# Second layer's input normalised in both of a token's possible forms ahead of the last routing mask

**Trace summary.** One profiled execution on the slowest core, in us unless ns is written; L12 is line 12 of the kernel. 1 busy time (PEld: TensorE's weight loads), 2 busy tenths in 40 slices (PEclk: granted clock), 3 DMA queues, 4 the chain that ended last, 5 costly groups with the idle time before them and its releaser, 6 DMA issues.

```text
span 586.0 us, 9941 instructions; the slowest of 8 cores (578.1 to 586.0 us)
## 1 busy us (share of the span) xinstructions
PE 477.9 (82%) x3133; PEld 149.9 (26%) x3133; DVE 462.2 (79%) x772; ACT 352.3 (60%) x690; POOL 180.8 (31%) x319
## 2 busy tenths in 40 slices
PE   5988689889898989997888789888889854788686
PEld 2322122222222222323212212221222620112233
DVE  6687598898889889895989898999992557892476
ACT  2126478678778868774777668677778120578111
POOL 7162036315332630443054226300215230000013
PEclk8999899899999999997999889999998995699998
DMA  1324300320121023011211310320000004000000
GB/s 36 86 48 130 76 24 14 69 58 3 30 65 45 3 65 74 2 31 44 65 40 34 67 40 2 73 47 4 1 3 3 1 13 92 13 3 2 1 1 18
DMA packets 24914, 20.85 MB, mean 36 GB/s; under 512 B 7512, under 2 KB 22432, under 8 KB 24864
## 3 DMA queue, kind: packets, MB, share of 16 engines
q1 hardware_dynamic: 24864, 20.23, 14.9%
HBM read 4.43 MB, written 0.26 MB: 8 GB/s over the span
## 4 chain that ended last, share of the span: by engine, by line
PE 41%; SPq 17%; DVE 15%; issue 11%; ACT 6%; DMA 6%; POOLq 3%; POOL 1%; DVEq 0%; ACTq 0%
PE ps_pv L942 15%; SPq L636 9%; PE ps_ring L922 9%; DVE negmax L1114 8%; SPq L650 5%; ACT prob L770 5%; DMA qkx<-negT 5%; PE ps_s L926 3%; PE ps_ring L983 3%; PE ps_pv L864 2%; PE ps_ring L858 2%; POOLq L506 1%; DVE pv_turned L1152 1%; PE ps_ring L1024 1%; SPq L639 1%
## 5 line engine op out<-in xcount | busy, mean ns | idle before, releaser
L1114 DVE TENSOR_REDUCE negmax<-ps_s 128x2 f32<-128x1024 f32 x288 | 343.2, 1208 | 50.2 <-PE ps_s L926 48.0
L770 ACT ACTIVATE prob<-ps_ring 128x512 f32<-128x512 f32 x576 | 304.9, 599 | 102.4 <-PE ps_ring L922 99.9
L922 PE MATMUL ps_ring<-qkx 64*128 64x512 bf16 x576 | 180.0, 393 | 52.4 <-DMA qkx<-negT 28.3
L926 PE MATMUL ps_s<-qkx 64*128 64x512 bf16 x576 | 179.1, 402 | 15.3 <-DMA qkx<-zeros 8.1
L942 PE MATMUL ps_pv<-prob,vx 128*32 128x512 f32 (+1 forms) x1264 | 162.3, 587 | 9.9 <-ACT prob L770 4.7
L922 PEld LDWEIGHTS ps_ring<-qkx 64*128 64x128 bf16 x576 | 39.7, 94 | 222.1 <-issue 99.1
L481 POOL TENSOR_TENSOR negparts<-negmax,one 128x16 bf16<-128x16 f32 x36 | 7.8, 216 | 201.6 <-DVE negmax L1114 201.6
L864 PE MATMUL ps_pv<-zeros,identb 128*128 128x512 bf16 x168 | 45.3, 404 | 12.3 <-POOL identb L668 2.6
L1152 DVE STREAM_TRANSPOSE pv_turned<-ps_pv 128x512 f32<-128x512 f32 x36 | 25.5, 709 | 28.7 <-PE ps_pv L942 28.7
L926 PEld LDWEIGHTS ps_s<-qkx 64*128 64x128 bf16 x576 | 36.8, 94 | 26.9 <-DVE negmax L1114 13.8
L942 PEld LDWEIGHTS ps_pv<-prob,vx 128*32 128x32 f32 x1264 | 26.2, 110 | 65.8 <-issue 36.9
(11 more groups left out here) (197 smaller groups left out, 396.2 us busy)
## 6 DMA issues: line engine op xcount, KB each, us to landing
qkx<-parts SPq DMA_DIRECT2D x216, 64.0 KB, 2.0
qkx<-negT SPq DMA_DIRECT2D x144, 3.0 KB
x_before<-in_x SPq DMA_DIRECT2D x8, 256.0 KB, 3.0
w_sb<-in_w SPq DMA_DIRECT2D x2, 512.0 KB
qkx<-zeros SPq DMA_DIRECT2D x28, 32.0 KB, 1.9
out<-prob SPq DMA_DIRECT2D x2, 128.0 KB, 1.7
raw<-in_wd SPq DMA_DIRECT2D x1, 176.0 KB, 2.4
wv<-in_wv SPq DMA_DIRECT2D x2, 64.0 KB, 3.1
```

What stands on the lines that cost most here:

```text
L770: sc.activation(prob[:, b % P_RING, hh, :], ps_side[bank], ACT.Exp).then_inc(copied[bank], 1)
L922: te.matmul(ps_side[bank], kx[slot][rows, h2, P * kt:P * (kt + 1)], qx[slot][rows, h2, :], start=True, stop=True).then_inc(filled[bank], 1)
L926: last = te.matmul(out, q, k, start=True, stop=True)
L1114: ve.tensor_reduce(negmax[:, unit % 2, u + 1 - PAIR:u + 1], ps_s[pair_place(unit, u)][:], X, ALU.max, negate=True).then_inc(max_done, 1)
```

**Timings so far.**

- median of 3 runs: 584.81 us
- profiled execution: 587.76 us
- its span, slowest core (core 5): 586.0 us
- spans of the 8 cores: 578.1 to 586.0 us
- busy in the span: TensorE matmul / VectorE / ScalarE / GpSimd: 477.9 / 462.2 / 352.3 / 180.8 us
- DMA, hardware queue's share of 16 engines: 14.9%

**Reference program.**

```python
x = L0_attn_x                                   # 8 sequences x 512 tokens x 128
x = x + _L0_attn_ref(_layernorm(x), ...)        # 16 heads of 8
x = x + _L0_ffn_ref(_layernorm(x), ...)         # 8 experts, below
x = x + _L1_attn_ref(_layernorm(x), ...)        # q, k, v, out with biases
x = x + _L1_ffn_ref(_layernorm(x), ...)         # gated, blockwise FP4

# _L0_ffn_ref, over the 4096 tokens of all sequences in order
idx  = argmax(x @ Wr + br);  mask = one_hot(idx, E)
pos  = cumsum(mask, axis=0) * mask
mask = mask * (pos < 512)                       # an expert takes its first tokens only
out  = sum(mask) * gate * (expert idx of gate * x)
```

**Modification.** Ahead of the last routing: the own tokens' positions within their sequence minus the capacity are computed once (`own`, giving `short`); the last two expert output tiles move to unit 5; the sum `routed + x1_own` (`x2a`) is formed, normalised and turned in unit 6 (`xT_taken`). The turned normalised x1 of the own sequence is kept in `xT_last` when unit 0 is routed. The tally of earlier sequences is rounded after unit 6, and the last mask is added to it on TensorE. When the last mask is there, `count` compares per expert, `spread` broadcasts the result over all partitions with one matmul, and a predicated copy overwrites `xT_last` by `xT_taken` where the token is taken. k, q, v read `xT_last`. `taken` and `x2` follow behind them.

For unit 7, the residual is added to the projection by four identity matmuls, statistics and centring read PSUM, and rstd is applied to the logits instead of the normalised tokens. The biases of k and q are added by one-row matmuls into the same banks. q and k of units 0 and LAST are split by ScalarE and VectorE in turn (`rest`, `second`, `third`) from PSUM. The zero rows of LAST are loaded during unit 7, the order of its row loads changes, and warm matmuls are moved, 24 of them now behind `taken` and two more per pair in LAST's first 26 steps.

```diff
-FIRST_ROW_ORDER = (0, 3, 5, 1, 4, 2)
+FIRST_ROW_ORDER = (0, 3, 1, 4, 5, 2)
+LAST_ROW_ORDER = (0, 1, 3, 4, 2, 5)
-YSTEP = (U * 4 + 6, U * 4 + 43, (LAST - 1) * U + 101, (LAST - 1) * U + 101)
+YSTEP = (U * 4 + 6, U * 4 + 43, U * 5 + 22, U * 5 + 58)
+EXPERTS += [(140, ("own",)), (U * 6 + 4, ("x2a",)), (U * 6 + 46, ("stats", 1)), (U * 6 + 50, ("ln", 1)),
+            (U * 6 + 58, ("xT", 1))]
 PREPARE_LAST = [
-    (-60, ("count",)), (-59, ("x2",)), (-43, ("stats", 1)), (-42, ("ln", 1)), (-38, ("xT", 1)), (-36, ("k",)),
-    (-35, ("q",)), (-34, ("qsplit",)), (-34, ("ksplit",)), (-31, ("v",)), (-30, ("xb",)),
-] + [(-33, ("rows", g)) for g in range(G)]
+PREPARE_LAST = [(START[LAST - 1] + U + 2 - START[LAST], ("zeros",)), (-60, ("count",)), (-58, ("spread",)), (-36, ("k",)),
+                (-35, ("q",)), (-34, ("v",)), (-33, ("taken",))]
+PREPARE_LAST += [(-34, (kind, j)) for kind, j in (("rest", "k"), ("rest", "q"), ("second", "k"), ("second", "q"),
+                                                 ("third", "k"), ("third", "q"))]
+PREPARE_LAST += [(-31, ("rows", g)) for g in range(G)] + [(-30, ("xb",))]
 WARM = {
-    LAST: [(-59, ("warm", 7, "count")), (-43, ("warm", 5, "stats1")), (-39, ("warm", 4, "rstd1")),
+    LAST: [(-59, ("warm", 1, "last")), (-57, ("warm", 2, "kept")), (-32, ("warm", 24, "kept")),
...
-                    warm = 2 if unit == OWN and u < LAG else 0
+                    warm = 2 if unit in (OWN, LAST) and u < LAG else 0
...
+                        if whole:                      # TensorE, proj of unit 7
+                            pe.wait_ge(xb_ready, unit + 1)
+                            for t in range(NT):
+                                te.matmul(ps[:, P * t:P * (t + 1)], ident[:], xb[unit % 2][:, t, :], start=(t == 0),
+                                          stop=False)
...
+                        for j, name in ((1, "k"), (0, "q")):      # TensorE, count
+                            wait_side_free(step, (name,), unit, biases_only=True)
+                            te.matmul(ps_side[BANK[(name,), unit]], bqk[0:1, j, :], ones_row[0:1, :], start=True,
+                                      stop=False)
                         pe.wait_ge(tally_ready, 1)
+                        for of in range(NT):
+                            te.matmul(ps[0:E, 0:1], tallyb[:, of, :], onesb[:, 0:1], start=(of == 0), stop=False)
+                        pe.wait_ge(last_ready, 1)
+                        for of in range(NT):
+                            last = te.matmul(ps[0:E, 0:1], last_maskb[:, of, :], earlierb[:], start=False,
+                                             stop=(of == NT - 1))
+                    if kind == "spread":
+                        wait_copied(pe, ("count",), unit)
+                        te.matmul(ps[:], onesb[0:E, :], kept[0:E, :], start=True, stop=True).then_inc(ps_filled, 1)
...
+                        if unit == LAST - 1:           # VectorE, logits
+                            dve.wait_ge(rstd_ready[2], unit + 1)
+                            for t in range(NT):
+                                last = ve.scalar_tensor_tensor(out=logit[:, t, :], in0=ps[:, E * t:E * (t + 1)],
+                                                               scalar=rstd[:, 2, t:t + 1], in1=br_sb[:], op0=ALU.mult,
+                                                               op1=ALU.add)
...
                     if kind == "count":                # VectorE
                         wait_filled(dve, piece, unit)
-                        ve.scalar_tensor_tensor(out=keep[:], in0=ps[:, 0:NT * E].rearrange("p (t e) -> p t e", t=NT),
-                                                scalar=float(CAP), in1=own_mask[:], op0=ALU.is_lt, op1=ALU.mult)\
+                        ve.tensor_scalar(kept[0:E, :], short[0:E, :], ps[0:E, 0:1], 0.0, ALU.add, ALU.is_lt)\
                           .then_inc(ps_copied, 1)
+                    if kind == "spread":
+                        wait_filled(dve, piece, unit)
+                        ve.copy_predicated(xT_last[:], ps[:].bitcast(U32), xT_taken[:]).then_inc(ps_copied, 1)
```

More of the change, by code:

```diff
@@ L109 @@
 }
+PREPARE_OWN = [s for s in PREPARE if s[1][0] not in ("qsplit", "ksplit")]
+PREPARE_OWN += [(-38, (kind, j)) for kind, j in (("rest", "q"), ("rest", "k"), ("second", "q"), ("second", "k"),
+                                                ("third", "q"), ("third", "k"))]
 def pieces_of(unit):
@@ L125 @@
     AT_STEP[_at].append((_piece, _unit))
-FILLING = ("neg", "proj", "xT", "q", "k", "v", "logits", "count", "maskT", "xgT", "h", "y", "xqT",
-           "silu", "up", "hqT", "down", "wT")
+FILLING = ("neg", "proj", "xT", "q", "k", "v", "logits", "count", "spread", "taken", "own", "maskT", "xgT", "h", "y",
+           "xqT", "silu", "up", "hqT", "down", "wT")
 BANKS = RING + S_RING * PAIR
@@ L204, in vector_does @@
     return (tile_at(step, 0) is None and (step > 0 or unit == OWN)
-            and (piece, unit) not in ((("ksplit",), LAST), (("fqh", 0), LAST), (("fmh", 0), LAST)))
-def scalar_rounds(step, unit):
-    return tile_at(step, 0) is None and (step > 0 or unit == OWN)
+            and (piece, unit) not in ((("fqh", 0), LAST), (("fmh", 0), LAST)))
 def ordinals():
@@ L320, in two_layers @@
         x0 = x2 = sb("x_before", [P, NT, D])
+        x2a = sb("x_if_taken", [P, NT, D])
+        xT_taken = sb("xT_taken", [P, T])
+        xT_last = sb("xT_last", [P, T])
+        short = sb("short", [P, T])
+        kept = sb("kept", [P, T], BF16)
+        last_maskb = sb("last_maskb", [P, NT, E], BF16)
+        earlierb = sb("earlierb", [P, 1], BF16)
         x1 = x3 = sb("x_after", [P, NT, D])
@@ L391, in two_layers @@
         w_ready = sem("w_ready")
-        bias_scaled = sem("bias_scaled")
+        bias_placed = sem("bias_placed")
+        routed_ready = sem("routed_ready")
+        x2a_ready = sem("x2a_ready")
+        last_ready = sem("last_ready")
         x_loaded = sem("x_loaded")
@@ L446, in two_layers @@
         loads[0] += [(b2_sb[0:E, :], b2)]
-        bias_loads = [(bqk1[32 * g + 16 * a:32 * g + 16 * (a + 1), j:j + 1],
-                       src.rearrange("(d g b a) o -> g a d (b o)", g=G, b=2, a=2)[g, a])
-                      for g in range(G) for a in range(2) for j, src in enumerate((bk1, bq1))]
+        bias_loads = [(bqk_in[0:1, j, :], src.rearrange("d o -> o d")) for j, src in enumerate((bk1, bq1))]
         def rows_in(unit):
@@ L476, in wait_bank_free, with split_in_three @@
                 engine.wait_ge(copied[BANK[piece, unit]], fills(piece, unit) - 1)
[L478 to L482, removed]
+        def split_in_three(engine, op, part, src, rest, done):
+            op.tensor_tensor(part(0), src, one[:].to_broadcast(list(src.shape)), ALU.mult).then_inc(done, 1)
+            engine.drain()
             op.tensor_tensor(rest, src, part(0), ALU.subtract)
-            second_and_third(engine, op, part, rest, done)
-        def second_and_third(engine, op, part, rest, done):
             engine.drain()
@@ L509, in elementwise @@
                 if op is nc.vector:
+                    if (n, unit) == (2, LAST - 1):
+                        wait_copied(engine, *XN_READER[piece, unit])
+                        bank = BANK[("proj",), unit]
+                        for t in range(NT):
+                            last = op.tensor_scalar(xn[:, t, :], ps_side[bank][:, P * t:P * (t + 1)],
+                                                    moments[:, n, t, 0:1], None, ALU.subtract)
+                        last.then_inc(copied[bank], 1)
+                        return
                     engine.wait_ge(rstd_ready[n], times(piece, unit))
@@ L537, in elementwise @@
                 split_in_three(engine, op, lambda n: parts[:, 3 * j + n, :], qk_f[:, j, :], qk_rest[:, j, :],
-                               parts_ready[j], first=not scalar_rounds(step, unit))
+                               parts_ready[j])
             if kind == "xb":
@@ L608, in _ @@
                     if kind == "biases":
-                        for dst, src in bias_loads[4 * piece[1]:4 * piece[1] + 4]:
-                            sp.dma_start(dst, src, allow_slow_non_contiguous=True).then_inc(biases_in, 16)
+                        for dst, src in bias_loads:
+                            sp.dma_start(dst, src).then_inc(biases_in, 16)
                     if kind == "raw":
@@ L614, in _ @@
                         sp.dma_start(raw[:, 2, 0:I], wd).then_inc(raw_in, 16)
+                    if kind == "zeros":
+                        wait_filled(sp, ("turned", U - 1), LAST - 2)
+                        for g in range(G):
+                            sp.dma_start(qkx[slot][NEG::8, 2 * g:2 * g + 2, 0, :], zeros[32 * g:32 * (g + 1), :])\
+                              .then_inc(qk_rows[slot][g], 16)
                     if kind == "rows":
@@ L622, in _ @@
                             sp.wait_ge(consts_ready, N_FIRST)
-                        if unit >= 2 and g == 0:
```

(121 more changed lines are left out.)

75 lines of the change are left out of this document (41 added, 34 removed).

**Estimate beforehand.** Bound at the change: one dependent chain without overlap, 28.9 us from residual addition to the last attention's first scores. Sum: 584.8 - 5.5 - 2.5 - 0.5 - 1.5 + 2.5 = 577.3 us; predicted 577.0, range 571.0 to 582.0.

**After the run.** The edit cost 0.85% of the run time.

The changed kernel takes 590.84 us (median of 5 runs, 588.31 to 591.57) against 584.81 us before: ratio 1.0085, 95% interval 1.0053 to 1.0116. It is slower by 5 us going by this ratio (the medians are 6.0 us apart); 577.0 us was forecast.

What follows compares the result with a forecast made beforehand.

Steps and rivals of the forecast that it cites:

- The charge for moved work: Sequences ahead of the end: output tiles, own count, turn and second statistics moved there were to add 2.5 us.
- Behind the count: From keep test to key matmul: 7.3 us become 1.8 us with both forms ready, 5.5 us less.
- Ahead of the count: Residual addition leaves the chain, logits no longer wait for rstd; with bias matmuls queued before the count, 2.5 us less.
- Key matmul to first scores: Stretch of 11.0 us: shorter query and key split, but value copy ahead of it on VectorE; 0.5 us less.
- The clock in the last attention: Dummy matmuls ahead of and within the last attention's scores hold up the granted clock; 1.5 us less.
- The way in which it would end slower: Moved work stalls several sequences by some 12 us in all, giving 587 us; chance of slower 0.05.

**Why the prediction was wrong.**

The main cause of the slower time is the two expert output tiles that moved from the end of sequence 7 into sequence 5. Put there alone, in the kernel before, they made sequence 5 6.5 us longer and the whole 596.7 us against 585.1; with their products left out and all four output tiles scaled out of their banks two steps earlier, the changed kernel took 580.29 us against 584.6 (ratio 0.9919). They cost in two ways, TensorE's time for their matmuls and a bank handed back late. The end of the kernel, where 10.0 us less were forecast, got 7.8 us shorter.

- **The charge for moved work, 2.5 us, is the step that failed.** What the moved work cost ahead of the end measured 10.6 us in all (sequence 7's last block at 459.4 instead of 448.8 us). The charge rested on a mean: TensorE busy 46.0 of 54 us leaves 8 us, more than the two tiles' matmuls take. But that idle time lies in small pieces between the pairs of scores: in sequence 5 of the kernel before, on core 4, in some 20 pieces, all but one of 1 us or less. A tile's 18 matmuls (nine in two passes) take 2.3 us in one block, the next scores stand behind them, and VectorE idled 2.73 us: the interval between two row maxima grew from 1.53 to 3.96 us, by the block's whole length. Leaving out the products took 3.0 us off sequence 5.
- **The hand-over of the bank was not in the sum at all.** The changed kernel scales each tile three steps behind its matmuls (before, the two tiles of sequence 4 had one step). That put the scaling on VectorE behind the next maxima, and TensorE's turned scores two pairs on need the same bank of a ring of three. This cost 1.1 to 1.2 us at each of the four tiles, the two in sequence 4 too, which had not moved. With the scaling one step behind, the changed kernel took 585.7 us instead of 590.84, so this is about 5 us of the loss. The Trainium skill, page "TensorE: Matmul & The Clock Gate", section "Architectural detail", says that VectorE takes its work strictly in order; the trace agrees, with a scaling that starts at 309.10 us on a bank that was full at 306.36. The Trainium skill, page "Perfetto Trace Analysis", section "Matmuls", asks for independent groups to rotate through banks so that emptying one overlaps the next group's matmuls; the trace shows what is paid where the rotation comes back to a bank that is not yet emptied, 1.70 us of TensorE waiting.
- **Behind the count: right.** 5.5 us less were forecast from the compare to the key matmul; 7.29 us became 1.81 on seven of eight cores.
- **Ahead of the count: 2.5 us forecast, 0.95 measured** (from the projection to the compare 11.81, then 10.86 us). That the two bias matmuls stand on TensorE in front of the count was seen, but undersized: they start 0.3 us after the last mask is ready and take 1.9 us. Without them the stretch was 8.95 us, 2.9 less than before, so the rest of this step was sized right. One row costs TensorE as much time as 128: 1.02 us for the two passes of a bias against 1.10 us for those of the key projection in the kernel before. The Trainium skill, page "TensorE: Matmul & The Clock Gate", section "Why this matters for your kernels", states the same for a matmul of 32 rows.
- **Key matmul to first scores: 0.5 us less forecast.** It came out as 10.1 us on four cores (10.9 before, median) and 11.7 to 12.4 on the other four, whose granted clock fell to the lower level around the key matmul; with the bias matmuls left out it was 10.1 on all.
- **The clock in the last attention: right in size, its means not tested.** Dummy matmuls were to hold the clock up there, worth 1.5 us; 1.3 us were measured from first scores to end. The granted clock of the first 15.5 us was 1.00 on four cores and 0.89 on four, where it had been 0.50 on all. That the clock is worth this much is seen between the cores of one kernel: in the changed kernel with the scaling one step behind, six cores at 1.00 took 40.7 to 40.8 us from the last attention's first row maximum to its last, and two at 0.89 and then 0.86 took 42.7 and 42.8. No run left the dummy matmuls out, so that they did it is not shown.
- **The way in which it would end slower** was named: the moved work stalls several sequences by 12 us. All endings slower together got a chance of 0.05, and nothing but the mean of busy times stood behind choosing 2.5 us instead.

Still open: sequence 2 is 1.2 us longer, with one interval of 3.64 instead of 1.73 us where the own count now stands; that piece was not tried alone. Nor was a kernel that keeps the products and spreads them over several steps.

**What to carry to other kernels.**

Work that is taken off an idle stretch is not free in a busy one: where an engine that takes its work in order paces a tight ring, as TensorE did here, charge the whole block, and look at the intervals between the pacing instructions at that step, not at the mean of busy times. Ask of each new piece also which bank it holds and behind what its reader stands; two steps of delay in the reader, at four tiles, cost as much here (about 5 us) as the matmuls of the two that moved (4.6 us off with their products left out). And what leaves an idle stretch may have kept TensorE's clock up there.

**What was not expected of the hardware.**

With the two tiles moved out of the end and nothing put in their place, the granted clock fell to 0.50 for 10 us or more of it on seven of eight cores, and the stretch from sequence 7's last block to the first scores became 2.2 us longer although it held less work.

In the changed kernel the clock fell on four of eight cores around the key matmul, behind the two bias matmuls of one row, 1.9 us, and on the other four 11 us later, at the last attention's first scores. In the three variants that keep these matmuls it fell on every core as well, on 16 of 24 around the key matmul. Without them it stayed at 1.00 on all eight, through the first 15.5 us of the last attention, although TensorE had less to do. What in the two matmuls makes it fall is not shown.
